# Side work spread over the expert units, the beginning reordered, and token weights sent with their rows so that transfers add the experts' outputs

### What does this kernel compute?

```python
x = x + tanh(g_xattn[0]) * xattn(layernorm(x), ctx, mask, ...)   # 16 heads of 16, 1500 context rows, 32 batches of 56 tokens
x = x + tanh(g_ffn[0]) * moe(layernorm(x), w_router, w_fc, w_proj)

def moe(x, w_router, w_fc, w_proj):                # 8 experts, 256 x 256 each
    top_vals, top_idx = top_k(x @ w_router, 2)
    probs = softmax(top_vals)
    w_tok = zeros(N, 8).at[rows, top_idx].add(probs)
    h = square(relu(einsum('nc,ecd->ned', x, w_fc)))
    y = einsum('ned,edc->nec', h, w_proj)
    return einsum('nec,ne->nc', y, w_tok)
```

### What does the change do?

At the beginning, the second context group is loaded ahead of the mask, the first keys are projected and evicted before the queries, and VectorE's order is changed. The remaining side work of the last pair is cut into smaller steps, one a unit, and the routing of the last two pairs is done for both at once. Each token's weight for its first expert, tanh(g) / (1 + ratio), is computed on GpSimd from a ratio that ScalarE takes by Exp, and is written into the row beside the address; the copy for the second expert gets it times the ratio. The second matmul's result is multiplied by the row's weight when it is evicted. `expert_rows` is laid out by token, then pair. At the end GpSimd issues eight transfers that add from `expert_rows` into `acc`, the second expert's part of a block after the first's; `expert_out` is gone. For the last two pairs VectorE takes a finished projection before it splits the next hidden values.

```diff
+BESIDE = {"sums": 3, "divide": 6, "out_proj": 10, "delta": 11, "delta_stat": 12, "centre": 14, "gamma": 15, "x_new": 16,
+          "x_stat": 17, "y_rows": 19, "y_turn": 20, "y_low": 22, "router": 23, "logits": 24, "most": 25, "first": 26,
+          "next": 27, "next_first": 28, "second": 29, "exps": 30, "sum": 31, "share": 32, "w_tok": 33}
...
+            sp.dma_start(raw[:, 1, :, :], a["ctxT"][1]).then_inc(raw_in[1], 16)
             sp.dma_start(mask_i[0:TC, :], a["mask"]).then_inc(mask_in, 16)
-            sp.dma_start(raw[:, 1, :, :], a["ctxT"][1]).then_inc(raw_in[1], 16)
...
-            for u in range(NU - NB, NU):
-                sp.wait_ge(back[u % NB], 16 * (u // NB + 1))
-            for b in range(len(CB)):
-                load_outputs(b)
+            for b, (j0, j1) in enumerate(CB):
+                sp.wait_ge(added[b], 32)
+                sp.dma_start(out[:, j0:j1, :], acc[0:PW, j0:j1, :]).then_inc(out_done, 16)
...
+            def share(j):
+
+                pool.wait_ge(ratio_done, j + 1)
+                pool.tensor_scalar(whole[0:PW, j % 2:j % 2 + 1], ratio[0:PW, j:j + 1], 1.0, None, ALU.add).then_inc(share_done, 1)
+                pool.wait_ge(share_done, 3 * j + 1)
+                pool.tensor_tensor(whole[0:PW, j % 2:j % 2 + 1], whole[0:PW, j % 2:j % 2 + 1], mone[0:PW, :], ALU.pow)\
+                    .then_inc(share_done, 1)
+                pool.wait_ge(share_done, 3 * j + 2)
+                pool.wait_ge(y_done, j + 1)
+                pool.tensor_tensor(y_row[0:PW, j % 2, D + 1:D + 2], tg[0:PW, 1:2], whole[0:PW, j % 2:j % 2 + 1], ALU.mult)\
+                    .then_inc(share_done, 1)
+                pool.wait_ge(share_done, 3 * j + 3)
...
+                    share(j)
...
+                    pool.tensor_tensor(y_copy[0:PW, j % 2, D + 1:D + 2], y_row[0:PW, j % 2, D + 1:D + 2], ratio[0:PW, j:j + 1],
+                                       ALU.mult).then_inc(copied, 1)
+                    pool.wait_ge(copied, 3 * j + 3)
...
-            for b, (j0, j1) in enumerate(CB):
-                for r in range(2):
-                    pool.wait_ge(scaled, 2 * b + r + 1)
-                    wait(pool, sum_done[1], 2 * b + r)
-                    pool.tensor_tensor(acc[0:PW, j1 - 1, :], acc[0:PW, j1 - 1, :], expert_out[0:PW, r, j1 - 1, :], ALU.add)\
-                        .then_inc(sum_done[1], 1)
+            for u in range(NU - NB, NU):
+                pool.wait_ge(back[u % NB], 16 * (u // NB + 1))
+            for r in range(2):
+                outputs = expert_rows[r * PW * NS:(r + 1) * PW * NS, :].rearrange("(p j) d -> p j d", j=NS)
+                for b, (j0, j1) in enumerate(CB):
+                    if r == 1:
+                        pool.wait_ge(added[b], 16)
+                    pool.dma_start(acc[0:PW, j0:j1, :], outputs[:, j0:j1, :], accum_op=ALU.add).then_inc(added[b], 16)
...
             x_transpose(0, first_side)
-            pe.wait_ge(wq_in, 16)
-            q_proj(0, first_side)
 
             pe.wait_ge(wlo_done, 1)
             k_proj(0, 0, 0)
             k_proj(0, 1, 0)
+            pe.wait_ge(wq_in, 16)
+            q_proj(0, first_side)
...
-                wait(pe, y2_evac, u - 1)
+                wait(pe, y2_evac, min(u - 1, NU))
+                wait(pe, acc_done, 2 * (u - 1 - NU))
...
+            def second_to_first(j):
+                act.wait_ge(picked, 2 * j + 1)
+                act.activation(ratio[0:PW, j:j + 1], top[0:PW, 0, j:j + 1], ACT.Exp, bias=top[0:PW, 1, j:j + 1], scale=-1.0)\
+                    .then_inc(ratio_done, 1)
...
             ctx_high(0, 0, 1)
-            x_transposed(0, first_side)
             for src, dst, arrived in ((wk, wk_hi, wk_in), (wv, wv_hi, wv_in)):
                 act.wait_ge(arrived, 16)
                 act.activation(dst[:, :, :], src[:, :, :], ACT.Copy).then_inc(whi_done, 1)
+            x_transposed(0, first_side)
+            act.wait_ge(cst_in, 16)
+            for m in range(KD):
+                k_hi_evac(0, m, 0)
             ctx_high(1, 1, 1)
             act.wait_ge(row_in, 16)
             act.activation(tg[:, :], gates[:, 0:2], ACT.Tanh).then_inc(tanh_done, 1)
             load_matrix(0)
-            act.wait_ge(cst_in, 16)
-            for m in range(KD):
-                k_hi_evac(0, m, 0)
             act.wait_ge(m_ready, 1)
...
+            def last_logits():
+                dve.wait_ge(lg_done, NP)
+                lg, parts = logit[0:PW, NS:NP, :], logit_ps[1][0:PW, 0:4 * NE].rearrange("p (j t e) -> p j t e", j=2, t=2)
+                then(dve.tensor_copy(lg, parts[:, :, 0, :]))
+                later(dve.tensor_tensor(lg, lg, parts[:, :, 1, :], ALU.add))
+
+            def last_most(r):
+
+                lg, best = logit[0:PW, NS:NP, :], top[0:PW, r, NS:NP]
+                settled()
+                if r == 1:
+                    then(dve.scalar_tensor_tensor(lg, pick[0:PW, NS:NP, 0, :], -BIG, lg, ALU.mult, ALU.add))
+                then(dve.tensor_reduce(best, lg, AX.X, ALU.max))
+                later(dve.tensor_tensor(hit[0:PW, :, :], lg, over_pairs(best), ALU.is_equal))
+
+            def last_first(r):
+                ht, rev = hit[0:PW, :, :], rev_e[0:PW, :].unsqueeze(1).to_broadcast([PW, 2, NE])
+                settled()
+                then(dve.tensor_tensor(ht, ht, rev, ALU.mult))
+                then(dve.tensor_reduce(firstof[0:PW, :], ht, AX.X, ALU.max))
+                later(dve.tensor_tensor(pick[0:PW, NS:NP, r, :], rev, over_pairs(firstof[0:PW, :]), ALU.is_equal))
...
             dve.wait_ge(xq_in, 16)
             statistics(0, 0, xq)
+            ctx_low(0, 0, 0)
             normalised(0, 0, xn, xq).then_inc(xn_done, 1)
-
-            ctx_low(0, 0, 0)
             ctx_low(0, 1, 0)
             for i, (src, hi, lo) in enumerate(((wk, wk_hi, wk_lo), (wv, wv_hi, wv_lo))):
                 dve.wait_ge(whi_done, i + 1)
                 dve.tensor_tensor(lo[:, :, :], src[:, :, :], plain(hi[:, :, :]), ALU.subtract).then_inc(wlo_done, 1)
             dve.wait_ge(cst_in, 16)
+            dve.wait_ge(mask_in, 16)
+            dve.tensor_scalar(m_bias[0:TC, :], mask_i[0:TC, :], 0.5, -FAR, ALU.is_le, ALU.mult).then_inc(m_ready, 1)
+            for m in range(KD):
+                k_lo_evac(0, m, 0)
             q_evac(0, first_side)
             q_split(0, 0)
+            for k in range(KD):
+                ctx_low(1, k, 1)
+            dve.wait_ge(row_in, 16)
+            dve.wait_ge(ones_done, 2)
+            v_evac_step(0, 0, 0)
             q_high(0, 0)
             q_low(0, 0)
-
-            dve.wait_ge(mask_in, 16)
-            dve.tensor_scalar(m_bias[0:TC, :], mask_i[0:TC, :], 0.5, -FAR, ALU.is_le, ALU.mult).then_inc(m_ready, 1)
-            dve.wait_ge(row_in, 16)
-            dve.wait_ge(ones_done, 2)
-            for m in range(KD):
-                k_lo_evac(0, m, 0)
-            for half in range(2):
-                v_evac_step(0, half, 0)
+            v_evac_step(0, 1, 0)
             dve.memset(o_ps[:, :], 0.0).then_inc(o_clear, 1)
             dve.memset(held[0][:, :], 0.0).then_inc(ylo_done, 1)
-            for k in range(KD):
-                ctx_low(1, k, 1)
...
-                    dve.tensor_copy(y2[:, u % NB, :], sc_ps[:, 2 + u % 2, 0:D]).then_inc(y2_evac, 1)
+                    dve.tensor_scalar(y2[:, u % NB, :], sc_ps[:, 2 + u % 2, 0:D], rows[:, u % RR, D + 1:D + 2], None, ALU.mult)\
+                        .then_inc(y2_evac, 1)
...
-                dve.wait_ge(acc_done, 2 * e + 2)
-                dve.sem_inc(y2_evac, 1)
...
                 if 1 <= u <= NU:
                     hidden_low(u - 1)
+                if u >= 2:
+                    take(u - 2)
                 if u >= NU:
                     hidden_low(u)
-                if u >= 2:
-                    take(u - 2)
-                for at in (0, 2, 4, 7, 8, 9, 12, 15, 18):
-                    if step(at) == u:
-                        beside_experts(at)
+                beside_experts(u)
             take(UT - 2)
             take(UT - 1)
-            for b, (j0, j1) in enumerate(CB):
-                for r, weight in enumerate((pr1, pr2)):
-                    dve.wait_ge(expert_in[b][r], 16)
-                    if r == 1:
-                        dve.wait_ge(sum_done[0], 2 * (j0 - b) + j1 - 1 - j0)
-                    for j in range(j0, j1 - 1):
-                        dve.scalar_tensor_tensor(acc[0:PW, j, :], expert_out[0:PW, r, j, :], weight[0:PW, j:j + 1],
...
-            ((np.arange(2)[None, :] * NS + np.arange(NS)[:, None]).reshape(1, -1) * PW + r[:, None]).astype(np.float32)], 1)),
+            ((np.arange(2)[None, :] * PW * NS + np.arange(NS)[:, None]).reshape(1, -1) + r[:, None] * NS).astype(np.float32)], 1)),
```

More of the change, by code:

```diff
@@ L152, in gated_cross_attention_moe @@
         e21 = sb("e21", [P, NP])
+        ratio = sb("ratio", [P, NS])
+        whole = sb("whole", [P, 2])
         pr1 = sb("pr1", [P, NP])
@@ L169, in gated_cross_attention_moe @@
         mhalf = sb("mhalf", [P, 1])
```

(147 more changed lines are left out.)

40 lines of the change are left out of this document (removed).

### What does the profiler show before the change?

How to read it: one execution, slowest core, us unless ns; L and a number is a source line. 1 busy time by engine, 2 the same in 40 slices (tenths; PEclk the granted TensorE clock), 3 DMA queues, 4 the chain that set the end, 5 groups by cost and what they waited for, 6 DMA issues and landing times.

```text
span 1172.5 us, 55936 instructions
## 1 busy us (share of the span) xinstructions
PE 1122.5 (96%) x24824; PEld 1075.5 (92%) x24824; DVE 861.9 (74%) x2004; ACT 663.9 (57%) x846; POOL 156.2 (13%) x186
## 2 busy tenths in 40 slices
PE   6899999999999999999999999999999999999784
PEld 5899999999999999999999999999999999988784
DVE  5567677777777777777777777777777777777667
ACT  3556565656565665656565656656565655554332
POOL 0000000011010111010111101010101100124421
PEclk9899999999999999999999999999999999999988
DMA  4212221212122222212121222212222212134306
GB/s 155 63 51 70 68 69 40 81 62 76 50 77 69 75 60 71 69 48 80 61 77 48 77 70 76 70 60 69 65 63 61 74 50 75 49 105 115 92 26 168
DMA packets 44654, 84.63 MB, mean 72 GB/s; under 512 B 12866, under 2 KB 27202, under 8 KB 44418
## 3 DMA queue, kind: packets, MB, share of 16 engines
q1 hardware_dynamic: 34706, 65.62, 19.2%
q10 hardware_dynamic: 6832, 8.92, 2.3%
q0 software_dynamic: 2880, 6.53, 1.5%
HBM read 70.32 MB, written 10.79 MB: 69 GB/s over the span
## 4 chain that ended last, share of the span: by engine, by line
PE 82%; DVE 13%; issue 2%; DMA 1%; ACT 1%; POOL 0%; SPq 0%; DVEq 0%; ACTq 0%; POOLq 0%
PE v_ps L615 22%; PE k_ps L618 21%; PE sc_ps L641 18%; PE o_ps L656 11%; DVE prob L1292 3%; DVE vst L1089 2%; DVE kl L1074 2%; PE sc_ps L558 1%; PE k_ps L673 1%; PE k_ps L680 1%; PE sc_ps L559 1%; PE sc_ps L560 1%; DVE c_lo L1080 1%; DMA raw<-in_ctxT 1%; DVE q_hi L1126 1%
## 5 line engine op out<-in xcount | busy, mean ns | idle before, releaser
L911 ACT ACTIVATE prob<-sc_ps,m_bias 125x896 f32<-125x896 f32 x384 | 377.4, 1009 | 327.7 <-PE sc_ps L641 327.3
L615 PE MATMUL v_ps<-wv_hi,c_hi 64*125 64x256 f32 x1520 | 311.5, 285 | 3.4 <-DVE c_lo L1080 2.8
L618 PE MATMUL k_ps<-c_hi,wk_hi 64*128 64x500 f32 x760 | 306.3, 403 | 0.0
L615 PE MATMUL v_ps<-wv_hi,c_lo 64*125 64x256 f32 x1520 | 301.5, 278 | 0.0
L615 PE MATMUL v_ps<-wv_lo,c_hi 64*125 64x256 f32 x1520 | 301.5, 278 | 0.0
L618 PE MATMUL k_ps<-c_lo,wk_hi 64*128 64x500 f32 x760 | 293.6, 386 | 0.0
L618 PE MATMUL k_ps<-c_hi,wk_lo 64*128 64x500 f32 x760 | 292.8, 385 | 0.0
L1089 DVE TENSOR_TENSOR vst<-v_ps,rowv 125x512 f32<-125x512 f32 x191 | 131.4, 688 | 181.2 <-PE v_ps L615 181.2
L1292 DVE TENSOR_SCALAR prob<-prob 125x896 f32<-125x896 f32 x384 | 235.6, 626 | 20.0 <-ACT prob L911 20.0
L615 PEld LDWEIGHTS v_ps<-wv_hi,c_hi 64*125 64x125 f32 x1520 | 226.6, 184 | 17.7 <-issue 6.3
L615 PEld LDWEIGHTS v_ps<-wv_hi,c_lo 64*125 64x125 f32 x1520 | 229.9, 183 | 0.0
(11 more groups left out here) (194 smaller groups left out, 1662.9 us busy)
## 6 DMA issues: line engine op xcount, KB each, us to landing
raw<-in_ctxT SPq DMA_DIRECT2D x96, 500.0 KB, 3.5
rows<-slot_rows SPq DMA_DIRECT2D x32, 132.0 KB, 2.2
w_raw<-in_we ACTq DMA_DIRECT2D x16, 256.0 KB, 4.8
rec<-inv_scratch SPq DMA_DIRECT2D x64, 56.0 KB, 2.0
expert_out<-expert_rows SPq DMA_DIRECT2D x6, 448.0 KB, 7.9
xq<-in_x ACTq DMA_DIRECT2D x16, 112.0 KB, 3.8
xr<-in_x ACTq DMA_DIRECT2D x16, 112.0 KB, 3.5
out_y<-acc SPq DMA_DIRECT2D x3, 448.0 KB, 3.1
```

The lines of the kernel that those rows point to most:

```text
L615: v_last = pe.matmul(v_ps[0:TC, j * D:(j + 1) * D], c_s[v_rows, cs], w_m[v_rows, k, :], start=begin and j == 0, stop=end, skip_group_check ...
L618: k_last = pe.matmul(k_ps[:, half, 0:TG], w[k_rows, k, ws], c_m[k_rows, :], start=begin, stop=end)
L911: act.activation(prob[0:TC, c % PB, :].rearrange("p (c n) -> p c n", c=2), sc_ps[0:TC, 2 * (c % 2):2 * (c % 2) + 2, 0:NH * S // 2], ACT.Ex ...
```

### How fast was the old version?

| | us |
| --- | --- |
| timed, median of 3 (lowest, highest) | 1176.19 (1175.33, 1176.25) |
| the profiled execution's own time | 1174.79 |
| its span | 1172.5 |
| PE busy | 1122.5 (96%) |
| DVE busy | 861.9 (74%) |
| ACT busy | 663.9 (57%) |
| POOL busy | 156.2 (13%) |
| PE busy in 0 to 10, 10 to 20, 20 to 30, 30 to 40 | 2.12, 7.23, 10.00, 5.54 |
| PE busy in 1110 to 1120, 1120 to 1130, 1150 to 1160 | 5.52, 9.09, 6.19 |
| granted clock in 1110 to 1120, 1120 to 1130 | 0.75, 0.91 |

### What was predicted before the run?

TensorE was taken to bound nearly the whole kernel. Tail end at 1158 and 2 us from the start gave span 1156; adding 3.7 us from span to timed median gave 1159.5 us, 8 times in 10 between 1153 and 1168.

### Faster or slower?

The edit saved 1.8% of the run time.

The kernel after took 1155.0 us (median of 4, 1154.46 to 1155.14) against 1175.88 us for the kernel before on the same chip: a ratio of 0.9822, 95% interval 0.9805 to 0.9839, 20.9 us less. A second set of runs of the same kernel gave 1155.73 against 1175.63 us, 0.9829 (0.9813 to 0.9845). The profiled span went from 1172.5 to 1153.2 us, 19.3 us less.

A forecast was written before the change was run, and what follows sets the result against it.

The forecast's parts named there:

- Side work spread: Expert stage: router block's small operations (5.2 us on the chain), spread over units, two pairs at once, take 6 us off.
- Last two pairs: Last experts: taking the projection before splitting hides 0.88 us of accumulation; 0.4 us allowed for each of eight, 3 us.
- Tail: Kernel end: additions start near 1136; store ends at 1153 at plain rate, 1164 at half; 1158 taken.
- Start: Kernel beginning: first pair's work waits at 19.07 for a context remainder landed at 13.54; earlier splitting gives 2 us.
- Hidden work: Attention stage: the weight's extra small operations on GpSimd and ScalarE should be hidden.
- The slower side: Kernel end: additions at a quarter rate, 50 us from 1136; span near 1187, kernel near 1189 us; slower given 0.05.

### Why was the prediction right, and where its terms were off?

The forecast was 1159.5 us, between 1153 and 1168, and faster; the time is 1155.0 us. Direction and range hold. That the time is only 4.5 us under the likeliest value is in part luck, since errors worked against each other. The first adding transfer started about 6 us earlier than the forecast had it once its 2 us for the start are taken off, and from there to the end it took 3 us longer, which leaves the span at 1153.2 us against 1156. The other 1.7 us are the step from span to time: the forecast added 3.7 us (its terms make 1159.7), the distance of the timed median of before from its profiled span, and in the kernel after that distance is 1.8 us.

**The main cause.** The largest part of the 20.9 us is that the expert units' stage stopped being held up by VectorE's side work. Between the first and the last scattering of a unit's result it took 80.9 us before and 69.3 us after, 11.6 us less. With the side work put back into blocks alone, this stretch took 75.7 us and the last scattering came 6.85 us later, and the kernel's ratio to before went from 0.982 to 0.989, about 8 us of time. So 6.4 of the 11.6 us are the placement. Some 2.7 us more are from routing two pairs at once, read by difference around the router block. In the last two units 1.3 us come from the order of the takes (5.9 us before, 4.6 after, 6.3 with that order turned back alone). The remaining 1.2 us are not assigned.

**Side work spread (6 us forecast, about 9 us of the stage's 11.6 measured: a term that was mis-sized).** The step said that the router block's 5.2 us, with the weights' block, the waits of the layer norm and some clock, are worth 6. The trace gives 5.9 us between units 22 and 24 alone, 4.6 us between units 11 and 14, where the layer norm's block made VectorE and GpSimd wait for each other, and 2.5 us after unit 24, of which the order of the takes is 1.3. One step back: after loses 1.8 us at unit 9, where the output projection, now two units earlier, waits for the packed rows' transfer. The estimate took the largest block almost alone. A part of the gain is clock: behind the block of before the granted clock was 0.52 from 1117 to 1122, about the lower level, and in after it is 1.00 from 1110 to 1130. By my estimate from these two figures that is 2.4 us of work time. The same matmul of 256 columns followed the last by 0.21 us at the lower level and by 0.12 us at the full clock. The Trainium skill, in "TensorE: Matmul & The Clock Gate", section "Back-to-back issue gap", gives the gap of a matmul taken by itself as columns over 1.2, or columns over 2.4 plus 2.5 ns, thus 0.213 and 0.109 us for 256 columns. By that rule the trace, which is a stream of weight loads and matmuls, agrees at the lower level and is a little over it at the upper.

**Last two pairs (3 us forecast).** The step said that taking the projection first shortens each of the eight experts by 0.4 us. This step failed in its reason, and its 3 us did not enter the sum, where the transfers ended later than the experts. An expert went from 2.99 to 2.76 us, but with the order turned back alone it takes 2.65 us, so the order is not what shortened it. What did was not run; the change also drops VectorE's wait for both sums before it releases TensorE, and that is only argued. Yet the order is worth time: turned back alone, the kernel took 1159.3 us against 1155.7 us beside it, 3.6 us more, since it delays the last units' results and with them the first adding transfer by 2.7 us; the other 0.9 us are not explained.

**Tail.** The step said that additions start near 1136, run between the full and half the plain rate, and end the span near 1158. They start at 1128.26, because the units were earlier, and the span ends at 1153.2. That is 25 us where the forecast had 22, so this stretch was mis-sized by 3 us: the additions took 20.6 us, to the fourth store at 1148.9, where the forecast had 19, and the stores behind them 4.3 us where it had 3. With the additions turned into plain transfers alone the kernel took 1149.2 us (ratio 0.978), and the rate went from about 195 to about 280 GB/s, a factor of 1.4: adding runs at 0.7 of the plain rate. The 195 GB/s lie about midway between the forecast's two bounds, 250 and half of it. The Trainium skill, in "Collectives: The Full Stack", section "The bandwidth ceiling: the fold count and why AG ≠ RS ≠ AR", says of reduce-scatter in a ring that it is slower not for the sum but for its two source reads, and puts it at about half the rate of the plain copy. The transfers here are no ring, and the measured 0.7 is milder than that half. One more read on one read and one write would by my estimate be 1.5 times the traffic, near the measured 1.4, but no run here shows why adding is slower. With the old loads and sums put back alone the kernel took 1160.0 us (ratio 0.987), so the new end is worth about 5.5 us, all of it behind the last scattering.

**Start (2 us forecast).** The exponentials of the attention stand 2.1 us earlier in the trace of after, from the first pair's work to the last pair. The step named the late split of the context, and its 2 us fit the two traces; it did not name the clock. Before, TensorE stood still for 2.8 us and then ran at a granted clock of 0.50; after, the pause is 0.5 us and the clock stays at 1.00. With the old order put back alone the kernel took 1157.2 us (ratio 0.985, about 3 us), and its attention was 3.7 us late in the profiled execution. That one had a span 2.1 us longer than the other three of the same kernel, so the 1.6 us beyond the two traces may belong to it alone; this was not settled.

**Hidden work.** That the weights' small operations in the attention would be hidden held: between the exponentials near 62 and 1002 the lead over before is 2.1 us at both ends.

**The slower side** needed additions at a quarter of the plain rate, to end the span near 1187 (with the forecast's own 3.7 us that is 1191 in time, where it said 1189). They run at 0.7 of the plain rate.

**The sum.** From the timed ratios, each put back alone: side work about 8 us, the old end about 5.5, the order of the last takes about 3.5, the start about 3. Together 20 us, and with the 2.7 us of routing two pairs at once, which none of them holds, 22.7, of 20.9. Each has an uncertainty of 2 to 3 us, so the parts are consistent with the whole, but this does not prove that they are independent.

### What carries over to other kernels?

When a stage ends in transfers that wait for its last result, read the lead at that result (here the last scattering), not at the last engine's end: side work, clock and the order of two evictions reached the end through it. Many small operations in one block that TensorE waits for cost their own length and, here, a lower clock for the next 5 us; split them so that each piece fits in the slack of one unit, and do several rows of work in one instruction. Transfers that add save the engines' sums and their buffers, but reckon with about 0.7 of the plain rate.

### What did the runs show of the hardware?

- Transfers that add from HBM into SBUF moved about 195 GB/s, the same transfers without the sum about 280 GB/s; 448 KB landed 8.1 and 5.5 us after issue.
- A pause of TensorE of 2.8 us at the start was followed by a granted clock of 0.50 from 20 to 22. With the old order put back, one of 2.56 us was followed by 0.90 from 20 to 22 and 0.50 from 22 to 24. One of 0.5 us left it at 1.00. After the router block, with 1.92 us of TensorE in 6.4 us, the next 5 us had 0.52 and the next 11 us 0.78.
- The same old order of work at the start stood 1.7 us apart in two kernels near 62 and 1.6 us near 1002, and the kernel after led the one before by 2.1 us at both. These few microseconds were neither regained nor lost again over the 940 us of attention between.
- Four executions of one kernel had spans from 1155.2 to 1157.5 us (the old start put back), and from 1151.9 to 1155.0 us (the kernel after, second set). A difference of 2 us between two traces is within that.
